# A graph network kernel of ten blocks: opening every block with the option that leaves out POOL's drain at its end

## What was changed

```diff
@@ prepare @@
-        block = ctx.enter_context(nc.Block())
+        block = ctx.enter_context(nc.Block(no_gpsimd_drain=True))
```

## The program it belongs to

```python
edge_index = jnp.stack([src, dst])
x = _layernorm(x + _L0_gnn_ref(x, edge_index, edge_attr_32, node_vec1, ...))
x = _layernorm(x + _L1_gnn_ref(x, node_vec1, src, dst, edge_attr_4, edge_attr_12, ...))
x = _layernorm(x + _L2_gnn_ref(x, node_vec1, src, dst, edge_attr_4, edge_attr_16, ...))
x = _layernorm(x + _L3_gnn_ref(x, node_vec1, edge_attr_16, edge_attr_4, src, dst, ...))
...
# in layers 1 to 3, h0/h1 linear in x, w = silu(features @ W1) @ W2
e0, e1 = h0[edge_src], h1[edge_src]
mid = products(w, e0, e1, edge_attr)
out = self_part(x) + segment_sum(mid, edge_dst, num_segments=N) @ W_out
```

## Baseline

| what | before |
|---|---|
| median of 3 executions | 7598.29 us |
| profiled execution: its own time | 7600.09 us |
| profiled execution: span | 7598.5 us |
| PE busy | 6354.2 us (84%) |
| DVE busy | 5151.5 us (68%) |
| POOL busy | 4630.2 us (61%) |
| ACT busy | 3590.8 us (47%) |
| mean granted TensorE clock | 0.913 |
| HBM read and written | 446.67 MB, 418.76 MB |

### Profiler output for the unedited kernel

The page is one execution under the profiler, slowest core; times in us unless marked ns, Lnnn a source line. Parts: engine busy times, 40 slices in busy tenths (PEclk is TensorE's granted clock), DMA queues, the critical chain, the costliest instruction groups (busy, mean ns, idle before and its releaser), DMA issues. The chain is left out here.

```text
span 7598.5 us, 170019 instructions
## 1 busy us (share of the span) xinstructions
PE 6354.2 (84%) x41862; PEld 5335.9 (70%) x41862; DVE 5151.5 (68%) x18665; ACT 3590.8 (47%) x10102; POOL 4630.2 (61%) x3930
## 2 busy tenths in 40 slices
PE   8899999999979888888879888888889888888800
PEld 7788888888868666666678667777678667767600
DVE  4699999999968666666668544444478544444478
ACT  2577777777768322222268422222268322222255
POOL 2466656566522588888832588888822578888811
PEclk9999999999989889998889899989999888888955
DMA  8433333333367444444467544444467444444477
GB/s 260 137 67 75 71 70 71 72 71 70 72 192 253 115 71 73 72 72 73 72 183 256 126 74 75 75 74 75 73 200 256 109 73 75 73 75 74 72 250 263
DMA packets 693121, 866.71 MB, mean 114 GB/s; under 512 B 241146, under 2 KB 481502, under 8 KB 693046
## 3 DMA queue, kind: packets, MB, share of 16 engines
q0 software_dynamic: 363776, 514.66, 34.5%
q1 hardware_dynamic: 328982, 350.86, 16.1%
q10 hardware_dynamic: 288, 0.33, 0.0%
HBM read 446.67 MB, written 418.76 MB: 114 GB/s over the span
## 5 line engine op out<-in xcount | busy, mean ns | idle before, releaser
L770 PE MATMUL c_p_z<-s_c_same_b,s_c_mid 128*128 128x256 f32 x3528 | 1316.5, 460 | 324.7 <-DVE s_c_mid L734 321.9
L623 POOL DMA_INDIRECT base<-s_c_out,s_c_slot x784 | 1288.6, 1644 | 279.1 <-issue 236.6
L651 ACT COPY s_c_zt<-c_p_z 128x768 f32<-128x768 f32 x588 | 469.5, 799 | 2013.3 <-PE c_p_z L771 2013.3
L612 POOL DMA_INDIRECT s_c_rows<-table,s_c_from_index x1176 | 1183.2, 1006 | 386.7 <-issue 354.1
L289 POOL DMA_INDIRECT base<-a_out,a_slot x392 | 647.1, 1651 | 632.9 <-PE a_p_xd L471 453.7
L783 PE MATMUL c_p_out<-w_c_out,s_c_zt 128*128 128x160 f32 (+3 forms) x7056 | 1003.0, 295 | 2.3 <-ACT s_c_out L662 1.7
L770 PEld LDWEIGHTS c_p_z<-s_c_same_b,s_c_mid 128*128 128x128 f32 x3528 | 630.4, 223 | 492.9 <-DVE s_c_mid L734 448.7
L783 PEld LDWEIGHTS c_p_out<-w_c_out,s_c_zt 128*128 128x128 f32 x7056 | 965.6, 204 | 2.9 <-ACT s_c_out L662 2.0
L334 ACT ACTIVATE a_prod<-a_tb,a_attr 128x160 f32<-128x160 f32 x3136 | 936.6, 417 | 17.4 <-PE a_tb L456 17.3
L771 PEld LDWEIGHTS c_p_z<-s_c_same_a,s_c_mid 128*128 128x128 f32 x3528 | 798.1, 226 | 146.4
L1188 PE MATMUL n_p_o<-w_node_a,s_n_xta 128*128 128x256 f32 x2352 | 781.4, 414 | 43.5 <-ACT s_n_tout L1050 33.7
(11 more groups left out here) (146 smaller groups left out, 15395.3 us busy)
## 6 DMA issues: line engine op xcount, KB each, us to landing
s_n_src<-base SPq DMA_DIRECT2D x392, 320.0 KB, 3.2
base<-s_n_bout POOLq DMA_DIRECT2D x294, 320.0 KB, 2.5
table<-s_n_tout POOLq DMA_DIRECT2D x294, 320.0 KB, 3.3
s_c_target_row<-dst_row SPq DMA_DIRECT2D x294, 256.0 KB, 3.1
acc<-w_zeros SPq DMA_DIRECT2D x49, 648.0 KB, 3.4
s_n_agg<-acc SPq DMA_DIRECT2D x98, 324.0 KB, 3.6
f_src<-x_segments SPq DMA_DIRECT2D x98, 320.0 KB, 4.1
base<-f_bout POOLq DMA_DIRECT2D x98, 320.0 KB, 4.0
```

Of the source, the lines that this page charges most:

```text
L612: pool.indirect_dma_start(rows[:, j, t, :], None, table, bass.IndirectOffsetOnAxis(ap=from_index[:, c, 2 * r + t:2 * r + t + 1], axis=0)). ...
L623: pool.indirect_dma_start(acc, bass.IndirectOffsetOnAxis(ap=slot[:, j % 4, t:t + 1], axis=0), out[:, j % 2, t, :], None, compute_op=ALU.ad ...
L651: nc.scalar.copy(zt[:, j % 2, :, :].rearrange("p k e -> p (k e)"), p_z[j % 2][:, 0:6 * P]).then_inc(z_copied, 1)
L770: nc.tensor.matmul(z, mid[:, s, 1, k, :], same_b[:, s, :], start=True, stop=False)
```

## Measured

The edit saved 0.69% of the run time.

The kernel takes 7545.6 us (median of 6 executions, 7543.79 to 7548.42) against 7598.35 us before (6 executions, 7594.51 to 7604.64). The ratio is 0.9931, 95% interval 0.9918 to 0.9943: 43 to 62 us less, 52.4 us at its middle. The profiled execution took 7546.85 us, its span was 7545.2 us, and its granted TensorE clock was 0.917.

What follows compares the result with a forecast made beforehand. PE's edge products and vector work bound the blocks, but at their ends all engines wait, in all but the preparation for POOL's drain; removing 24.2 + 5.9 + 13 + 5.9 = 49 us gives 7549 us, range 7540 to 7563 us.

Steps and rivals of the forecast that it cites:

- Edge blocks: At the ends of the four edge blocks, POOL's whole drain goes: 4.47 us once, 6.59 us three times, 24.2 us.
- First and last pass: At the end of each, the distance from SP's drain to the end of POOL's goes: 5.9 us each.
- Middle passes: At their ends, the distance from SP's drain to the end of POOL's goes: 4.4 to 4.2 us, 13 us for three.
- The first doubt: At the program's end, the last 5.9 us may come back through the same wait, leaving a gain of 35 to 45 us.
- The second doubt: At the next block's start, first gathers or stores may pay for the drain's DMA queue work, leaving 35 to 45 us.
- The clock, the way to a slower kernel: In PE-bound stretches, a granted clock lower by a hundredth returns about 70 us: about 7620 us; slower by over 0.2%: 0.02.

## Afterwards

### Why the prediction was right

**What it said.** Drains of POOL end every block; the distance from the last arrival of another engine, or the whole drain in the edge blocks, goes; 24.2 + 5.9 + 13 + 5.9 = 49 us less, 7549 us, with 7540 to 7563 us as the range. The kernel took 7545.6 us, a ratio of 0.9931 (0.9918 to 0.9943). The mechanism and the size both came out, and the terms below match block by block, so the hit is not luck.

**The main cause of the gain is POOL's drain ahead of each barrier, which four engines sat out.** Without it the stretch between the last arrival and the barrier's exit fell from 4.4 to 6.8 us to 0.2 to 0.3 us in nine blocks, 48.2 us in all. With one hand-written drain of POOL put back at each block's end, and the semaphore-only barriers kept, the kernel took 7588.16 us, the ratio to the kernel before was 0.9994 (0.9985 to 1.0004), and the drains had their old lengths to 2 ns.

**Terms.** Edge blocks: 24.2 us foretold, 4.3 + 3 x 6.5 = 23.8 us measured. First and last pass: 5.9 us each foretold, 5.9 and 5.8 us measured. Middle passes: 13 us foretold, 4.3 + 4.2 + 4.2 = 12.7 us measured. Together that is 48.2 us against 49. The remaining 5 us between the two profiled spans lie in the blocks' bodies with mixed signs. The timed difference has an interval of 43 to 62 us, so 49 us and 52 us can't be told apart. That the gain lies in these nine pauses is shown by the trace, not by the times.

**The first doubt, that the program's end makes it wait anyway, was empty.** The last barrier's stretch fell from 6.1 to 0.3 us in the trace, and the time outside the span stayed the same: 7600.09 - 7598.5 = 1.6 us before and 7546.85 - 7545.2 = 1.65 us after.

**The second doubt, that the drain does work which the next block's first gathers or stores would pay, was half founded.** The drain does work. With all transfers landed it takes 0.46 us with 5 transfers since the last drain, 1.19 us with 14, 8.05 us with the 98 of the last pass, and 0.04 us when a drain directly precedes it. But POOL's gathers and scatters did not grow without it (1006 ns before and 1007 ns after for the gathers of the edge blocks, 1644 and 1643 ns for their scatters), and the first gather of each edge block took 1.02 to 1.03 us in both kernels. So left out, that work shows up nowhere in this kernel.

**What the prediction did not settle is what the drain's length is made of.** It said that in the node passes POOL's drain begins while its last stores are still landing, and counted only the distance from SP's arrival to the drain's end. That distance was right, but it doesn't follow that the rest of the drain is a wait for the landing. In the kernel before, with POOL made to wait for its stores first, the drain still took 6.90 us in the middle passes (7.48 before) and 8.05 us in the last (8.62 before), and the kernel grew to 1.0017 of its time (1.0007 to 1.0027). Taking it for such a wait made me expect at most 7559 us for the drain moved to the next block's start, where the kernel took 7560.49 us (0.9955 of before, 0.9938 to 0.9971), with drains of 8.06 and 6.90 us ahead of the edge blocks where I had put 5.9 and 4.4 us.

**The clock, the way to a slower kernel, did not move against it.** The doubt was that shorter pauses would lower TensorE's granted clock. In 30 us behind two of the barriers it was 0.74 and 0.73 before, 0.75 and 0.73 after, with 0.50 in the first 10 us behind the first of them in both kernels. The mean over the span went from 0.913 to 0.917: it was 0.917 to 0.918 in all six executions of the changed kernel and 0.912 to 0.915 in the 38 of the kernel before that were measured beside the experiments. Most of that rise is no faster work. The pauses stood at 0.50, and taking 48.2 us at 0.50 out of the span raises the mean to 0.916 by itself. What the last 0.001 is, no run shows; PE's busy time went from 6354.2 to 6340.4 us, and the blocks' bodies together are 5 us shorter.

**What replaces the drain.** The Trainium skill (DMA: Bandwidth & Descriptors, Two DMAs through the same engine are not ordered) says that the completion semaphore is the ordering a kernel author has, and that the data has landed at its full increment. The trace agrees: in the first middle pass of the changed kernel POOL issues its last store at 2504.2 us, the last stores there took 2.9 to 3.3 us to land, and SP, which waits for them, arrives at 2507.3 us. These waits of SP or POOL for each block's last writes stayed, and they are what now ends each block, 0.2 to 0.3 us ahead of the exit.

### What to carry to other kernels

Where blocks end with an engine that has already waited, by semaphores, for all of POOL's transfers, POOL's drain ahead of the barrier is removable time: read its length in the trace and count only what stands behind the last other arrival. If it has to stay, put it where POOL is idle: behind the barrier no cost showed in the node passes (bodies of 392.2 to 396.5 us with it, 392.9 to 397.3 us without) while in the edge blocks it held up the first gather by 5 to 6 us, and some 18 of the 52 us were given back. An extra wait for the stores ahead of the drain made it worse (13 us here), and an early drain near the block's end only moved the cost (0.9996 of before, 0.9987 to 1.0006).

### What the runs showed of the hardware

POOL's drain is work with a length of its own, not only a wait. With all transfers landed it took 0.46 us for 5 of them, 1.19 us for 14 and 8.05 us for 98, and 0.04 us with none. By these numbers my estimate is 0.04 us plus 0.08 us for each, whether a transfer was a gather, a scatter or a plain store. For more transfers that does not hold, and the drain is even shorter: 6.90 us after 196 stores, and after 784 gathers and scatters 4.47 us in layer 0 and 6.59 us in the edge blocks. What bounds it, and why 4.47 and 6.59 us differ, no run here shows. With stores under way and little to work through, it ends when they have landed, as SP's wait does (3.6 to 3.8 us in the middle passes, with 4 stores since an early drain).

The Trainium skill (PSUM — Partial Sum Buffer, Engine vs sequencer instructions) says that a "drain waits for the engine to go fully idle". For POOL the trace shows more than that: 6.90 us with its engine idle and its last store landed. The Trainium skill (DMA: Bandwidth & Descriptors, SWDGE vs HWDGE vs iDMA) says that for transfers issued from GpSimd a core of that engine computes the descriptors in software and appends them to rings. That the drain grows with the number of transfers, up to 98 of them, would fit some upkeep of these rings; that is argued and not shown, as no run here looked into them.
